# Splitting a reciprocal root into three bf16 parts on VectorE in place of GpSimd, in a fused window-attention kernel

**Profile.** One profiled execution on the slowest core, in us unless ns is written; L12 is line 12 of the kernel. 1 busy time (PEld: TensorE's weight loads), 2 busy tenths in 40 slices (PEclk: granted clock), 3 DMA queues, 4 the chain that ended last, 5 costly groups with the idle time before them and its releaser, 6 DMA issues.

```text
span 1341.0 us, 38426 instructions; the slowest of 8 cores (1334.5 to 1341.0 us)
## 1 busy us (share of the span) xinstructions
PE 1100.5 (82%) x16908; PEld 539.5 (40%) x16954; DVE 997.3 (74%) x1447; ACT 787.0 (59%) x1218; POOL 264.2 (20%) x135
## 2 busy tenths in 40 slices
PE   1477998989899989898989898989898989358863
PEld 1234353535353535353534444444444444123321
DVE  5235778787887878787878787878787878586742
ACT  0243747575757565757576666666666766235664
POOL 0201303131312113131313131313131310100000
PEclk9778999999999999999999999999999999778996
DMA  3000000101001010101010101010101000369896
GB/s 87 1 3 28 10 29 8 44 20 38 30 34 34 34 33 35 33 35 33 35 33 34 34 32 35 19 49 6 61 3 65 3 34 3 106 149 191 261 272 156
DMA packets 47753, 72.06 MB, mean 54 GB/s; under 512 B 8924, under 2 KB 43364, under 8 KB 43620
## 3 DMA queue, kind: packets, MB, share of 16 engines
q1 hardware_dynamic: 43900, 52.67, 14.7%
q10 hardware_dynamic: 3688, 16.93, 3.1%
HBM read 34.84 MB, written 33.62 MB: 51 GB/s over the span
## 4 chain that ended last, share of the span: by engine, by line
DVE 42%; PE 36%; ACT 6%; issue 5%; SPq 5%; DMA 2%; ACTq 1%; POOL 1%; another core or an unknown queue 1%; DVEq 0%; POOLq 0%
DVE mx L1108 11%; DVE f L1126 9%; DVE rows_in L1126 9%; PE ps L619 7%; PE ps L692 4%; SPq L366 4%; PE ps L480 3%; PE ps L598 3%; PE ps L634 3%; PE ps L585 2%; PE ps L705 2%; ACT rows_in L837 2%; PE ps L553 2%; DVE rstd_rows L1093 2%; DVE z L1226 2%
## 5 line engine op out<-in xcount | busy, mean ns | idle before, releaser
L405 POOL TENSOR_TENSOR rstd<-var,half_neg 128x32 f32<-128x32 f32 x32 | 201.2, 6288 | 860.0 <-DVE var L1087 860.0
L898 ACT ACTIVATE rows_in<-ps 128x512 f32<-128x512 f32 x256 | 132.2, 603 | 149.4 <-PE ps L598 149.3
L1108 DVE TENSOR_REDUCE mx<-ps 128x8 bf16<-128x512 f32 x256 | 161.4, 682 | 66.0 <-PE ps L559 66.0
L947 ACT ACTIVATE rows_in<-ps,hidden 128x512 f32<-128x512 f32 x256 | 156.7, 687 | 83.9 <-PE ps L692 83.9
L837 ACT ACTIVATE rows_in<-ps,vecs,qmask 128x512 f32<-128x512 f32 x128 | 99.5, 777 | 128.8 <-PE ps L522 128.0
L1126 DVE SCALAR_TENSOR_TENSOR f<-x,channels,f 128x1024 f32<-128x1024 f32 x128 | 162.9, 1280 | 12.3 <-ACT f L921 4.9
L1126 DVE SCALAR_TENSOR_TENSOR rows_in<-rows_in,channels 128x1024 f32<-128x1024 f32 x128 | 163.9, 1280 | 8.3 <-issue 0.2
L692 PE MATMUL ps<-z,w 64*128 64x512 f32 x512 | 137.6, 648 | 26.1 <-DVE mx L1108 17.3
L619 PE MATMUL ps<-rows_in,v 128*64 128x64 f32 x4096 | 133.5, 223 | 7.7 <-DVE z L1226 6.2
L619 PEld LDWEIGHTS ps<-rows_in,v 128*64 128x64 f32 x4096 | 125.1, 138 | 34.5 <-issue 30.5
L1226 DVE STREAM_TRANSPOSE z<-ps 128x1024 f32<-128x1024 f32 x64 | 79.6, 1244 | 65.2 <-PE ps L619 65.2
(11 more groups left out here) (193 smaller groups left out, 1517.3 us busy)
## 6 DMA issues: line engine op xcount, KB each, us to landing
rows_out<-in_x SPq DMA_DIRECT2D x16, 1024.0 KB, 5.3
out<-rows_out SPq DMA_DIRECT2D x56, 192.0 KB
rows_in<-y_scratch SPq DMA_DIRECT2D x10, 1024.0 KB, 10.7
y_scratch<-f ACTq DMA_DIRECT2D x8, 1024.0 KB, 4.4
y_scratch<-rows_in ACTq DMA_DIRECT2D x7, 1024.0 KB, 4.1
rows_in<-y_scratch SPq DMA_DIRECT2D x3, 896.0 KB, 12.8
rows_in<-y_scratch SPq DMA_DIRECT2D x3, 768.0 KB, 15.5
max_rows<-mx_t SPq DMA_DIRECT2D x128, 4.0 KB, 1.7
```

Source lines behind the costliest of these rows:

```text
L405: return tt(rstd[:], var[:], half_neg[:], ALU.pow).then_inc(S[signal], 1)
L898: actf(prob[:, o % 2, b, :], ps[:, s_bank + b, :], ACT.Exp).then_inc(S["exp_done"], 1)
L947: actf(hid[:, k % 2, j, :], ps[:, f_banks[j], :], ACT.Gelu, bias=b_1[:, j // 2:j // 2 + 1]).then_inc(S["gelu_done"], 1)
L1108: V.tensor_reduce(mx[:].rearrange("p (a c) -> p a c", c=32)[:, 2 * (j % 2):2 * (j % 2) + 2, c0:c0 + 4], ps[:, guard_bank(k, j // 2) + j % ...
```

**Starting point.**

| | before |
|---|---|
| time, median of 3 runs | 1343.65 us (1342.61 to 1343.89) |
| profiled execution, its own time | 1342.78 us |
| profiled execution, span of the slowest core | 1341.0 us (all eight: 1334.5 to 1341.0) |
| TensorE (PE) busy | 1100.5 us, 82% |
| VectorE (DVE) busy | 997.3 us, 74% |
| ScalarE (ACT) busy | 787.0 us, 59% |
| GpSimd (POOL) busy | 264.2 us, 20% |
| chain that ended last, by engine | DVE 42%, PE 36%, ACT 6%, issue 5%, SPq 5% |
| turn of the parts (L1093) in that chain | 2% |
| GpSimd's power (L405), 32 times | 201.2 us, 6288 ns each |

**Reference program.**

```python
def _layernorm(x, g, b):
    mu = x.mean(-1, keepdims=True)
    var = ((x - mu) ** 2).mean(-1, keepdims=True)
    return (x - mu) * jax.lax.rsqrt(var + EPS) * g + b

x_hw = jnp.transpose(x, (0, 2, 3, 1))
xn = _layernorm(x_hw, norm1_g, norm1_b)          # the first norm
qkv = windows(xn) @ qkv_w + qkv_b
attn = softmax(q @ k.T * scale + bias)
x_hw = x_hw + (attn @ v) @ proj_w + proj_b
xn = _layernorm(x_hw, norm2_g, norm2_b)          # the second norm
ffn = gelu(xn @ ffn_w1 + ffn_b1) @ ffn_w2 + ffn_w2_b
x_hw = x_hw + ffn + depthwise_conv3x3(x_hw)
# layer 1: tanh gate from the image's mean, 3x3 filter per group, two scaled parts
```

**Modification.** The four steps that GpSimd runs after the power of the first norm are removed, together with the zero block that they used and their semaphore. VectorE now makes the three parts with five small instructions of 128x32, each waiting for the one before it, directly ahead of the turn. These are the same five instructions that it already ran for the second norm. They wait for `rstd_ready`, which GpSimd now raises at the end of the power.

```diff
@@ GpSimd @@
-            nc.gpsimd.memset(zero32[:], 0.0).then_inc(S["pool_prep"], 1)
-            pool.wait_ge(S["pool_prep"], 2)
+            pool.wait_ge(S["pool_prep"], 1)
...
             def root(t):
 
-                n = 5 * t
-                power(first_norm(t), "pool_step")
-                whole, zero = (b[:].rearrange("p (b s) -> p b s", s=2) for b in (rstd, zero32))
-                pool.wait_ge(S["pool_step"], n + 1)
-                tt(rstd3[:, :, 0:2], whole, zero, add).then_inc(S["pool_step"], 1)
-                pool.wait_ge(S["pool_step"], n + 2)
-                tt(whole, whole, rstd3[:, :, 0:2], sub).then_inc(S["pool_step"], 1)
-                pool.wait_ge(S["pool_step"], n + 3)
-                tt(rstd3[:, :, 2:4], whole, zero, add).then_inc(S["pool_step"], 1)
-                pool.wait_ge(S["pool_step"], n + 4)
-                tt(whole, whole, rstd3[:, :, 2:4], sub).then_inc(S["pool_step"], 1)
-                pool.wait_ge(S["pool_step"], n + 5)
-                tt(rstd3[:, :, 4:6], whole, zero, add).then_inc(S["rstd_ready"], 1)
+                power(first_norm(t), "rstd_ready")
@@ VectorE @@
+            def split_rows(n, which):
+
+
+                rest = rstd[:].rearrange("p (b s) -> p b s", s=2)
+                split(V.tensor_copy(rstd3[:, :, 0:2], rest))
+                split(V.tensor_tensor(rest, rest, rstd3[:, :, 0:2], ALU.subtract))
+                split(V.tensor_copy(rstd3[:, :, 2:4], rest))
+                split(V.tensor_tensor(rest, rest, rstd3[:, :, 2:4], ALU.subtract))
+                split(V.tensor_copy(rstd3[:, :, 4:6], rest))
+                turn_rstd(n, which)
...
             variance(1)
             dve.wait_ge(S["rstd_ready"], 1)
-            turn_rstd(1, 0)
+            split_rows(1, 0)
...
                 def turn_first():
                     if more:
                         dve.wait_ge(S["rstd_ready"], g + 1)
-                        turn_rstd(first_norm(g), 0)
+                        split_rows(first_norm(g), 0)
...
                     if T + 1 < LAST:
                         dve.wait_ge(S["rstd_ready"], T + 3)
-                        turn_rstd(first_norm(T + 2), 0)
+                        split_rows(first_norm(T + 2), 0)
                     taps(12, CUT)
```

More of the change, by code:

```diff
@@ L170, in bass_window_block @@
         rstd_rows = sb("rstd_rows", [128, 2, BANK], BF16)
-        zero32 = sb("zero32", [128, 32])
         mx = sb("mx", [128, 128], BF16)
@@ L229, in bass_window_block @@
         names = """const_loaded strip_loaded bias_loaded prep_mm prep_ev dve_chain dve_prep bn_root bn_var flush_chain pool_prep ready
-            x_loaded ln_mm ln_read squared stats var_ready rstd_ready pow_ready split_step pool_step var_step rstd_rows_in
+            x_loaded ln_mm ln_read squared stats var_ready rstd_ready pow_ready split_step var_step rstd_rows_in
             qk_mm q_ready k_ready guard_mm guard_max v_mm v_ready max_tp max_copied max_in
@@ L391, in _ @@
         def _(pool):
-            add, sub = ALU.add, ALU.subtract
             nc.gpsimd.memset(half_neg[:], -0.5).then_inc(S["pool_prep"], 1)
-            nc.gpsimd.memset(zero32[:], 0.0).then_inc(S["pool_prep"], 1)
-            pool.wait_ge(S["pool_prep"], 2)
+            pool.wait_ge(S["pool_prep"], 1)
             pool.wait_ge(S["bn_var"], 1)
@@ L1094, in turn_rstd, with split @@
                     S["rstd_rows_in"], 1)
+            n_split = [0]
+            def split(ins):
+                n_split[0] += 1
+                ins.then_inc(S["split_step"], 1)
+                dve.wait_ge(S["split_step"], n_split[0])
+            def split_rows(n, which):
[6 more added lines that the diff above has]
+                turn_rstd(n, which)
             def apply1(t, k):
@@ L1180, in apply2 @@
                                     ALU.mult).then_inc(S["ln_read"], 1)
[L1182 to L1187, removed]
+                n_added = [4]
                 def split_rstd():
                     dve.wait_ge(S["pow_ready"], T + 1)
[L1192 to L1198, removed]
+                    split_rows(second_norm(T), 1)
                 def last_halves(first, end):
```

**Outcome.** The kernel now needs 2.6% more time.

| | before | after |
|---|---|---|
| time, median of 4 runs | 1343.13 us (1341.62 to 1343.89) | 1378.35 us (1376.97 to 1379.14) |
| ratio to before, 95% interval | | 1.0263 (1.0245 to 1.0280) |
| profiled execution: span of the slowest core | 1341.0 us | 1375.1 us |
| spans of the eight cores | 1334.5 to 1341.0, mean 1338.2 us | 1365.1 to 1375.1, mean 1370.4 us |
| granted TensorE clock, median of the cores | 0.954 | 0.943 |

The account below looks back on a forecast made before the run. The prediction took VectorE to bound the kernel at the first norm's turn, with TensorE idle until then: +15.4 us in 14 tiles and -1.0 us in the prologue give +14.4 us, 1358.0 us; expected 1357.5 us, between 1353.5 and 1360.5 us.

Parts of the forecast that it names:

- small discount: Whole kernel: likeliest time put slightly below the sum of 1358.0 us, at 1357.5 us, for time that may come back.
- GpSimd's part is off the critical path in the steady tiles: First norm's turn, steady tiles: GpSimd's parts are ready 3.3 us before the turn, so removing its steps gives nothing.
- the split's own time, 14 x 1.10 us: First norm's turn, 14 tiles: VectorE's five added instructions delay each turn by 1.10 us, together +15.4 us.
- The route to the other side: Attention stage: shorter VectorE waits make up the later turn, leaving only the prologue's gain, about 1342.7 us; within 0.2%: 0.02.
- the prologue gives back about 0.5 us at each of its two roots: Prologue: VectorE's split replaces most of the 1.68 us from power's end to turn, about 0.5 us each, together -1.0 us.
- some of it may come back where TensorE's longer waits let it be granted a little more of its clock: Steady tiles: longer TensorE waits may earn slightly more clock, one reason for 1357.5 us instead of 1358.0 us.
- the wait before: First norm's turn, kernel before: TensorE waits 1.79 us and is released by the turn, taken as evidence against recovering the delay.

**Why the prediction was wrong.**

The prediction was +14.4 us, 1357.5 us with a small discount; the kernel took 1378.35 us against 1343.13, which is +35.2 us. The direction was right, and the size was short by a factor of more than two.

**The main cause.** The change delays VectorE's turn of the reciprocal root by 1.10 us in each of 14 tiles. That is 15.4 us of the loss. Another 15 us are lost in the steady part (the 13 tiles from the turn of tile 2 to that of tile 15) because TensorE is granted half its clock (0.50, 1.2 GHz) for stretches inside the tiles. They are of two kinds. Behind the turn, where TensorE's wait grew from 1.6 to 2.7 us, half clock followed 8.9 of 13 turns in place of 0.4. At the second norm, some 44 us later, the waits are unchanged, yet stretches there rose from 1.5 to 2.8 in 13 tiles. Together there were 11.6 stretches in place of 1.9, and each costs 1.56 us: 15.1 us. The rest lies behind the turn of tile 15 (+2.9 us in the mean core, with 9.2 us more at half clock) and in the slowest core's larger distance from the others (4.7 us above the mean, 2.8 us before). What shows it is the changed kernel with four unneeded matmuls that keep TensorE busy while it waits for the turn. VectorE's split was still there and the tile without half clock still took 69.22 us, but no turn was followed by half clock. The product with the values went back from 3.56 to 2.08 us and the kernel took 1363.7 us, 15 us less. It still lost 20 us against the kernel before. In its steady part 14 us of that are the longer tile and 3 us half clock at the second norm, where 5.4 stretches were left.

**Right: GpSimd's part is off the critical path in the steady tiles.** The prediction read that its parts were ready 3.3 us before the turn, so that taking its four steps away gives nothing there. GpSimd's busy time fell by 58.5 us and no steady tile got shorter: a tile without half clock went from 68.14 to 69.25 us. The kernel before with VectorE's turn delayed by 1.04 us, and GpSimd's work untouched, lost 29 us, so GpSimd is not needed for most of the loss; what makes the last 6 us was not tested.

**Right: the split's own time, 14 x 1.10 us, lies fully on the path.** It was read from the same five instructions at the second norm. After the change the turn starts 1.09 us behind the split's start, and the tile without half clock grew by 1.1 us, so nothing took the delay up. The route to the other side, that shorter waits in the attention stage would take it up, did not occur.

**Right, and small: the prologue gives back about 0.5 us at each of its two roots.** The wait from the power's end to the turn went from 1.68 us to 1.13 us. Timelines of POOL and DVE after, at the first root:

```profile
47.08 5.44 POOL L402 TENSOR_TENSOR rstd<-var,half_neg 128x32 f32<-128x32 f32 x1 [9.33 <-DVE var L1072]
...
52.55 0.18 DVE L1092 CAST rstd<-rstd 128x32 bf16<-128x32 f32 x1 [5.62 <-POOL rstd L402]
...
53.65 0.71 DVE L1078 STREAM_TRANSPOSE rstd_rows<-rstd 128x512 bf16<-128x512 bf16 x1
```

The power ends at 52.52 (47.08 + 5.44), and the turn starts at 53.65.

**The step that failed: "some of it may come back where TensorE's longer waits let it be granted a little more of its clock".** The clock's answer has the other sign. A longer wait of TensorE brought half clock behind it, and the term should have been +15 us in the steady tiles, and up to +20 us with what lies behind them and in the slowest core, not a discount of half a microsecond. The sum priced VectorE's delay by the time it lasts and left out what TensorE does after it. The Trainium skill, "TensorE: Matmul & The Clock Gate", in its section "Part 1: The HAM clock gate", states that the array runs at one of two rates, set by how busy TensorE has been recently; the trace agrees, with 0.50 and 1.00 as the only levels in the clock's records.

**Also wrong: the wait before.** The prediction took 1.79 us from a row in which the first matmul of a pair has no record; the wait was 1.6 us. This changed nothing of the sum, but it hid that nearly all waits of the kernel before, 104 of 112, are shorter than any that had half clock behind it.

**What would have been the right range.** The loss isn't proportional to the delay. With delays of 0.22, 0.50 and 1.04 us at the same place the kernel took 1360.5, 1378.3 and 1372.9 us. The tile's own growth explains 3, 7 and 15 us of these; most of the rest is half clock in the steady tiles. The wait's length counts at the turn: none of 208 waits of 1.6 us had half clock behind it, neither in the kernel before nor in one whose tile was made 0.65 us longer by work on TensorE with the wait left as it was. Nine of the 16 waits of 1.9 us in these two kernels had it. From 1.8 us on, a wait of a given length is followed by half clock in one tile and not in the next: 1.8 us in 36 of 112 cases, 2.7 us in 77 of 112. The length isn't all, though: at the second norm, whose waits were untouched, the kernel with the longer tile had 7.5 stretches in place of 1.5. Where in time the waits fall changes with the tile's length and may be the reason, which no run sets apart. The same page of the Trainium skill, in the same section, says that the number of matmuls at the lower rate differs from run to run with the gate's phase at the kernel's start; the trace agrees in so far as equal waits had unequal outcomes here.

**What stays open.** Why the second norm is nearly free of half clock in tiles of 68.14 us and of 69.18 us (1.5 and 1.1 stretches in 13 tiles) and not in tiles of 68.64 and 68.79 us (9.0 and 7.5), and which wait there brings it on. With the turn filled, putting unneeded matmuls into the waits of 0.6 us and 0.56 us there as well changed nothing (1364.2 against 1363.7 us); the wait of 1.26 us between two groups of feed-forward matmuls was left as it was and wasn't tried.

**What to carry to other kernels.**

When a change lengthens an idle time of TensorE that recurs in every tile, price the granted clock behind it too: here 1.1 us of delay cost 1.1 us in an undisturbed tile and another 1.56 us in each stretch of half clock that came with it. A period that has almost none of it can be left with very little, here 0.2 us, so look at the granted clock behind each such wait, and not only at the chain of waits. Unneeded matmuls into a bank that is overwritten next can buy the clock back (15 us here).

**What the runs showed of the hardware that was not expected.**

- A delay of 0.22 us a tile, 3 us in all, cost 17 us; a delay of 0.50 us cost as much as the split of 1.1 us (1378.3 and 1378.35 us).
- Waits of TensorE of 1.8 us were enough for half clock behind them, in 36 of 112 cases, while none of 208 waits of 1.6 us at the same place was followed by it.
- The half clock came to a place whose waits were not changed: from 1.5 to 7.5 stretches in 13 tiles at the second norm when the tile got 0.65 us longer by work on TensorE itself.
- Three back-to-back bf16 matmuls of 128x512 took 0.81 us at full clock and 1.15 us where the half clock had begun.
- The Trainium skill, "TensorE: Matmul & The Clock Gate", in its section "Part 1: The HAM clock gate", puts the penalty of the ramp to full clock under 1% of a typical kernel's span. The half clock here is another matter, as it recurs behind waits inside the tiles: 11.6 stretches of 1.56 us are 18 us, 1.3% of 1375 us.
